# An attention layer in fp32 by split halves: another order of ScalarE's copies, K projected ahead of Q, and another way to K's norm on all partitions

## What was changed

ScalarE: the high parts of the probabilities come first in each head's step; the copy of K two heads ahead moves to the end of the step before, and V's second half moves from the end of the loop to behind the first two copies of the probabilities. VectorE takes V's second low part behind the second scores, and TensorE waits for it only before the third weighted product. K is projected before Q, and the last pair of the projection stage is taken out of the loop and interleaved with the first copies for attention. K's squares are summed over the partitions by one matmul with a matrix of ones, which leaves the sum in every partition at once; square root (ScalarE) and reciprocal (VectorE) are then taken on the 128x512 tile, where before four one-column sums, a root, a reciprocal, a product with the identity and a second matmul with ones were used.

```diff
             def load_qk(b, p):
-                load_w(0, use0(b, "project") + p, wq_v[:, :, bass.ds(p * W2, W2)])
-                load_w(1, use1(b, "project") + p, wk_v[:, :, bass.ds(p * W2, W2)])
+                load_w(0, use0(b, "project") + p, wk_v[:, :, bass.ds(p * W2, W2)])
+                load_w(1, use1(b, "project") + p, wq_v[:, :, bass.ds(p * W2, W2)])
...
@@ -406,13 +408,16 @@
                 if b:
                     pool.memset(ones, 1.0).then_inc(ones_ready, 1)
                 pool.wait_ge(acc_zero, b + 1)
-                with pool.Fori(0, PAIRS) as p:
+                def add_square(p, u):
+                    unit = 4 * (b * PAIRS + p) + u
+                    pool.wait_ge(squared, unit + 1)
+                    pool.wait_ge(sq_added, unit + 2)
+                    acc = slots[:, 4 + u // 2, :]
+                    nc.gpsimd.tensor_tensor(acc, acc, slots[:, 6 + u % 2, :], ALU.add).then_inc(sq_added, 1)
+
+                with pool.Fori(0, PAIRS - 1) as p:
                     for u in range(4):
-                        unit = 4 * (b * PAIRS + p) + u
-                        pool.wait_ge(squared, unit + 1)
-                        pool.wait_ge(sq_added, unit + 2)
-                        acc = slots[:, 4 + u // 2, :]
-                        nc.gpsimd.tensor_tensor(acc, acc, slots[:, 6 + u % 2, :], ALU.add).then_inc(sq_added, 1)
+                        add_square(p, u)
 
                 def k_low(h, hh, e):
                     pool.wait_ge(qk_hi_ready, 2 * h + 1)
@@ -433,14 +438,18 @@
                     if part:
                         op.then_inc(w_ready[0], 1)
 
+                add_square(PAIRS - 1, 0)
                 k_low(h0, 0, 0)
-                k_low(h0 + 1, 1, 1)
-                pool.wait_ge(rms_step, 4 * b + 4)
+                for u in range(1, 4):
+                    add_square(PAIRS - 1, u)
+                pool.wait_ge(rms_step, 3 * b + 3)
                 for c in range(TC):
                     neg_maxima(h0, 0, c)
+                k_low(h0 + 1, 1, 1)
                 with pool.Fori(0, PAIRS - 1) as p:
                     for e in range(2):
                         hh = 2 * p + e
+                        pool.wait_ge(p_ready, TC * (h0 + hh + 1))
                         k_low(h0 + hh + 2, hh + 2, e)
                         for c in range(TC):
                             neg_maxima(h0 + hh + 1, 1 - e, c)
...
 
                 wait_xT(act, b)
-                with act.Fori(0, PAIRS) as p:
+                def evict(p, u):
+                    unit = 4 * (b * PAIRS + p) + u
+                    hh = 2 * p + u % 2
+                    src = bank[4 + u][:, :]
+                    act.wait_ge(sq_added, unit + 1)
+                    act.wait_ge(proj_done, unit + 1)
+                    nc.scalar.activation(slots[:, 6 + u % 2, :], src, ACT.Square,
+                                         bias=(bk_c, bq_c)[u // 2][:, bass.ds(hh, 1)]).then_inc(squared, 1)
+                    if u < 2:
+                        nc.scalar.activation(ks[:, hh, :], src, ACT.Identity, bias=bk_c[:, bass.ds(hh, 1)])\
+                            .then_inc(proj_free, 1)
+                    else:
+                        nc.scalar.activation(qs[:, hh, :], src, ACT.Identity, bias=bqg[:, bass.ds(hh, 1)],
+                                             scale=gqk[:, bass.ds(hh, 1)]).then_inc(proj_free, 1)
+
+                with act.Fori(0, PAIRS - 1) as p:
                     for u in range(4):
-                        unit = 4 * (b * PAIRS + p) + u
-                        hh = 2 * p + u % 2
-                        src = bank[4 + u][:, :]
-                        act.wait_ge(sq_added, unit + 1)
-                        act.wait_ge(proj_done, unit + 1)
-                        nc.scalar.activation(slots[:, 6 + u % 2, :], src, ACT.Square,
-                                             bias=(bq_c, bk_c)[u // 2][:, bass.ds(hh, 1)]).then_inc(squared, 1)
-                        if u < 2:
-                            nc.scalar.activation(qs[:, hh, :], src, ACT.Identity, bias=bqg[:, bass.ds(hh, 1)],
-                                                 scale=gqk[:, bass.ds(hh, 1)]).then_inc(proj_free, 1)
-                        else:
-                            nc.scalar.activation(ks[:, hh, :], src, ACT.Identity, bias=bk_c[:, bass.ds(hh, 1)])\
-                                .then_inc(proj_free, 1)
+                        evict(p, u)
 
                 def qk_high(hh, e, i):
 
...
@@ -574,37 +586,42 @@
                     nc.scalar.activation(qs[:, hh, :], bank[O_BANK[e]][:, :], ACT.Identity,
                                          bias=bv_c[:, bass.ds(hh, 1)]).then_inc(o_free, 1)
 
-                act.wait_ge(proj_free, 4 * PAIRS * (b + 1) + 4)
+                act.wait_ge(proj_free, 4 * (PAIRS * (b + 1) - 1) + 4)
                 if b:
                     act.wait_ge(merged, TC * b)
-                for e in range(2):
-                    for i in range(2):
-                        qk_high(e, e, i)
+                qk_high(0, 0, 0)
+                evict(PAIRS - 1, 0)
+                qk_high(0, 0, 1)
+                evict(PAIRS - 1, 1)
+                qk_high(1, 1, 0)
+                evict(PAIRS - 1, 2)
+                act.wait_ge(rk_sum, b + 1)
+                act.wait_ge(eps_ready, 2)
+                nc.scalar.activation(rk_rows[:, :], bank[2][:, :], ACT.Sqrt, bias=eps[:, 0:1], scale=1.0 / INNER)\
+                    .then_inc(rk_root, 1)
+                evict(PAIRS - 1, 3)
                 act.wait_ge(rms_sum, b + 1)
-                act.wait_ge(eps_ready, 2)
-                nc.scalar.activation(rms[:, :], bank[3][:, 0:2 * TC], ACT.Sqrt, bias=eps[:, 0:1], scale=1.0 / INNER)\
+                nc.scalar.activation(rms[:, :], bank[4][:, 0:TC], ACT.Sqrt, bias=eps[:, 0:1], scale=1.0 / INNER)\
                     .then_inc(rms_step, 1)
 
-                nc.scalar.activation(carrier[:, 0:1], gk_c[:, 0:1], ACT.Exp)
-                v_high(PAIRS * b, 0)
-                act.wait_ge(rk_spread, b + 1)
-                nc.scalar.activation(rk_rows[:, :], bank[2][:, :], ACT.Copy).then_inc(rk_ready, 1)
+                nc.scalar.activation(table[:, :], gk_c[:, 0:1], ACT.Exp)
                 for c in range(TC):
                     exps(h0, 0, c)
-                v_high(PAIRS * b, 1)
+                v_high(PAIRS * b, 0)
+                qk_high(1, 1, 1)
+                qk_high(2, 0, 0)
 
                 def oT_high(hh, m, early=False):
                     nc.scalar.activation(oT_buffers(m, early)[0], qs[:, hh, :], ACT.Copy).then_inc(oT_hi_ready, 1)
 
-                def head_step(hh, e, last, next_pair=None):
+                def head_step(hh, e, last, pair, next_k=True):
 
                     h = h0 + hh
                     more = not (last and e)
-                    if not last:
-                        act.wait_ge(s_done, TC * (h + 1))
-                        qk_high(hh + 2, e, 0)
                     pT_high(h, 0)
                     pT_high(h, 1)
+                    if e == 0:
...
+                        v_high(pair, 1)
                     if last and not e:
 
                         act.wait_ge(v_done, 2 * PAIRS * (b + 1))
@@ -616,25 +633,29 @@
                     if more:
                         exps(h + 1, 1 - e, 1)
                     pT_high(h, 3)
-                    if next_pair is not None:
+                    if e and not last:
                         act.wait_ge(pT_used, TC * h + 4)
-                        v_high(next_pair, 0)
+                        v_high(pair + 1, 0)
                     if more:
                         exps(h + 1, 1 - e, 2)
                         exps(h + 1, 1 - e, 3)
                     if not last:
                         qk_high(hh + 2, e, 1)
                     store_o(h, e, hh)
+                    if next_k:
+                        act.wait_ge(s_done, TC * (h + 2))
+                        qk_high(hh + 3, 1 - e, 0)
                     if last and not e:
                         oT_high(2, 2, True)
                         oT_high(3, 3, True)
 
-                with act.Fori(0, PAIRS - 1) as p:
-                    head_step(2 * p, 0, False)
-                    head_step(2 * p + 1, 1, False, PAIRS * b + p + 1)
-                    v_high(PAIRS * b + p + 1, 1)
+                with act.Fori(0, PAIRS - 2) as p:
+                    for e in range(2):
+                        head_step(2 * p + e, e, False, PAIRS * b + p)
                 for e in range(2):
-                    head_step(HEADS - 2 + e, e, True)
+                    head_step(HEADS - 4 + e, e, False, PAIRS * (b + 1) - 2, e == 0)
+                for e in range(2):
+                    head_step(HEADS - 2 + e, e, True, PAIRS * (b + 1) - 1, False)
 
 
                 def oT_high_four(p):
...
@@ -852,25 +873,17 @@
                         split_slab(i, (use0, use1)[i](b, "project") + p)
 
 
-                dve.wait_ge(proj_done, 4 * PAIRS * (b + 1) - 2)
```

(85 more changed lines are left out.)

## What the kernel has to compute

```python
x = layernorm(x + attention(x))          # x: (2, 512, 512) fp32
x = layernorm(x + ffn(x))

def attention(x):
    q = rms_norm(x @ Wq + bq, gq)        # Wq, Wk, Wv: (512, 4096); the norm runs over all 4096 columns
    k = rms_norm(x @ Wk + bk, gk)
    v = x @ Wv + bv                      # 32 heads of 128
    p = softmax(q @ k.T / sqrt(128))     # per head, 512 x 512
    return (p @ v) @ Wo + bo             # Wo: (4096, 512)

def ffn(x):                              # gate, up, down with rank-16 additions
    return down(silu(gate(x)) * up(x))   # 512 -> 1376 -> 512
```

## Baseline

| | |
|---|---|
| time, median of 3 (lowest, highest) | 1415.74 us (1415.26, 1416.46) |
| the profiled execution: time, span | 1415.63 us, 1413.8 us |
| TensorE matmuls busy | 1391.4 us, 98% of the span |
| VectorE busy | 980.5 us, 69% |
| ScalarE busy | 782.7 us, 55% |
| GpSimd busy | 569.7 us, 40% |
| chain that ended last | TensorE 88%, VectorE 4%, issue 3%, ScalarE 2% |
| attention loop, batch 0 | about 206 to 513 us of the span |
| granted TensorE clock in it | full speed (2.4 GHz) |
| VectorE RECIPROCAL 128x2, mean of one | 161 ns |
| VectorE RECIPROCAL 128x8, mean of one | 191 ns |
| one K=128 matmul of 512 columns, start to start | 0.23 us |

### Its profile

How to read it: one execution, slowest core, us unless ns; L and a number is a source line. 1 busy time by engine, 2 the same in 40 slices (tenths; PEclk the granted TensorE clock), 3 DMA queues, 4 the chain that set the end, 5 groups by cost and what they waited for, 6 DMA issues and landing times.

```text
span 1413.8 us, 24700 instructions
## 1 busy us (share of the span) xinstructions
PE 1391.4 (98%) x7355; PEld 1177.6 (83%) x7355; DVE 980.5 (69%) x2194; ACT 782.7 (55%) x1479; POOL 569.7 (40%) x639
## 2 busy tenths in 40 slices
PE   8999999999999999999999999999999989999998
PEld 7888888888888888888888888888888878888886
DVE  5555568888888886675555688888888867554324
ACT  4444467777777762234444677777777622232222
POOL 4555543233333337645555432333233366322212
PEclk9999999999999999999999999999999999999999
DMA  4333310010011024333333100110110252412002
GB/s 136 99 94 96 97 31 17 29 30 30 15 30 30 15 75 142 103 119 104 89 104 89 30 25 20 30 30 15 30 30 15 79 166 89 162 36 65 12 0 90
DMA packets 74478, 88.12 MB, mean 62 GB/s; under 512 B 4977, under 2 KB 59969, under 8 KB 74449
## 3 DMA queue, kind: packets, MB, share of 16 engines
q1 hardware_dynamic: 73808, 85.66, 19.9%
q0 software_dynamic: 640, 2.10, 0.4%
HBM read 83.55 MB, written 4.19 MB: 62 GB/s over the span
## 4 chain that ended last, share of the span: by engine, by line
PE 88%; DVE 4%; issue 3%; ACT 2%; DMA 1%; ACTq 1%; SPq 0%; POOL 0%; DVEq 0%; POOLq 0%
PE bank L1056 23%; PE bank L1058 23%; PE bank L1057 23%; PE bank L1168 6%; PE bank L1148 4%; PE bank L1144 4%; PE bank L1143 4%; DVE pT_lo L899 2%; ACT pT_hi L563 1%; DMA w_stage<-wo 1%; ACT slots L557 0%; PE bank L1078 0%; DVE qk_hi L732 0%; DMA slots<-xT 0%; DVE w_lo L737 0%
## 5 line engine op out<-in xcount | busy, mean ns | idle before, releaser
L557 ACT ACTIVATE slots<-slots,neg_max,rq 128x512 f32<-128x512 f32 x256 | 208.6, 815 | 120.2 <-POOL neg_max L426 117.8
L415 POOL TENSOR_TENSOR slots<-slots 128x512 f32<-128x512 f32 x128 | 183.8, 1436 | 157.2 <-ACT slots L540 156.6
L899 DVE TENSOR_TENSOR pT_lo<-bank,pT_hi 128x512 fp32r<-128x512 f32 x256 | 176.0, 687 | 77.6 <-ACT pT_hi L563 77.6
L732 DVE CAST w_hi<-w_stage 128x512 fp32r<-128x512 f32 x224 | 100.3, 477 | 167.1 <-PE bank L1058 152.3
L1056 PE MATMUL bank<-xT_hi,w_hi 128*128 128x512 f32 x508 | 197.7, 389 | 0.5 <-DVE w_lo L737 0.5
L1058 PE MATMUL bank<-xT_hi,w_lo 128*128 128x512 f32 x508 | 197.6, 389 | 0.0
L1057 PE MATMUL bank<-xT_lo,w_hi 128*128 128x512 f32 x508 | 197.6, 389 | 0.0
L737 DVE TENSOR_TENSOR w_lo<-w_stage,w_hi 128x512 fp32r<-128x512 f32 x160 | 179.5, 1162 | 0.0
L881 DVE CUSTOM_DVE_ANT_0 slots<-bank,rk_rows 128x512 f32<-128x512 f32 x256 | 175.0, 685 | 0.0
L419 POOL TENSOR_TENSOR qk_lo<-ks,qk_hi 128x512 fp32r<-128x512 f32 x64 | 83.2, 1302 | 202.5 <-ACT qk_hi L551 202.5
L563 ACT ACTIVATE pT_hi<-bank 128x512 fp32r<-128x512 f32 x256 | 143.7, 588 | 33.7 <-PE bank L1168 33.4
(11 more groups left out here) (162 smaller groups left out, 3090.4 us busy)
## 6 DMA issues: line engine op xcount, KB each, us to landing
w_stage<-wq SPq DMA_DIRECT2D x32, 512.0 KB, 3.8
w_stage<-wk SPq DMA_DIRECT2D x32, 512.0 KB, 3.8
w_stage<-wv SPq DMA_DIRECT2D x32, 512.0 KB, 3.8
w_stage<-wo SPq DMA_DIRECT2D x32, 512.0 KB, 3.3
gu_stage<-gate_w SPq DMA_DIRECT2D x5, 512.0 KB, 4.0
gu_stage<-up_w SPq DMA_DIRECT2D x5, 512.0 KB, 5.0
wd<-down_w SPq DMA_DIRECT2D x1, 2560.0 KB, 12.6
slots<-xT SPq DMA_DIRECT2D x2, 1024.0 KB, 6.1
```

The source lines that it names most:

```text
L415: nc.gpsimd.tensor_tensor(acc, acc, slots[:, 6 + u % 2, :], ALU.add).then_inc(sq_added, 1)
L557: nc.scalar.activation(slots[:, s, :], slots[:, s, :], ACT.Exp, bias=neg_max[:, s:s + 1], scale=rq[:, c:c + 1], accum_out=row_sum[:, s:s + ...
L899: nc.vector.tensor_tensor(pT_lo[:, j % 2, :], bank[2 + j % 2][:, :], f(pT_hi[:, j % 2, :]), ALU.subtract).then_inc(pT_ready, 1)
```

## On the chip

Run time went down by 1.1%.

| | before | after |
|---|---|---|
| time, median (lowest, highest) | 1415.5 us (1413.29, 1416.46) | 1398.94 us (1398.44, 1399.45) |
| ratio, 95% interval | | 0.9885 (0.9868 to 0.9902) |
| span of the profiled execution | 1413.8 us | 1397.6 us |

The kernel before was timed again with the experiments, so it stands there with 1415.32 or 1414.8 us.

A forecast was written before the change was run, and what follows sets the result against it. The prediction took TensorE, busy 98% of the span, as the bound. From 1415.7 us it took 12.5 for the attention loop and 2 for the start of attention, giving 1401.2 us, range 1396 to 1409.

The forecast's parts named there:

- main mechanism: Attention loop, even heads: VectorE's late low part of the probabilities stops TensorE about 0.43 us per pair; moving two copies removes it.
- Two terms of the sum: Attention loop, 12.5 us saved; start of attention in both batches, 2 us saved.
- The low part can start 0.6 us earlier, more than the 0.43 us lost.: Attention loop, even heads: with V's second half and K's copy elsewhere, the probabilities' low part starts about 0.6 us earlier.
- 0.4 us x 31 even heads, 12.5 us.: Attention loop: 0.4 us saved in each of 31 even heads, 12.5 us in all.
- the strongest way to the other side: Attention loop: V's low part delays later low parts and normalisation, TensorE stops 0.5 us more per even head, 1431 us; slower 0.05.
- Net 1 us a batch: Between projections and attention: the new order's gain less what comes back is 1 us a batch, 2 us in all.
- The gross gain: Start of attention: projection and scores over K's reciprocal chain and four one-column sums dropped, about 2.5 us a batch.
- what comes back: Start of attention: partly hidden reciprocal, and late Q's sums, head 1's Q and exponentials, may give 1.5 us back.
- The reciprocal on the tile: Start of attention: reciprocal of 512 columns estimated at 2.7 us from those of two and eight columns, partly hidden.

## Looking back

### Why the prediction was right, and where it counted wrong

The prediction said 1401.2 us, range 1396 to 1409, faster by over 0.2% with 0.90; the kernel went from 1415.5 to 1398.94 us. Direction, range and main mechanism held. Two terms of the sum were mis-sized, with opposite signs: the attention loop by 0.7 us too much, the start of attention by 2.4 us too little. That the forecast came within 2.3 us owes something to this.

**The main cause.** TensorE was the bound, at 98% busy, and it stopped once in nearly every even head (the first of each pair) of the attention loop, because the low part of the transposed probabilities came late. In ScalarE's list two copies of about 0.6 us, V's second half and K two heads ahead, stood between TensorE's last V matmul and the copy of the probabilities. The change takes both away. An even head went from 10.61 to 10.17 us, the same as an odd one. The attention stage, from the first scores of head 1 to the transposes of the last head, gave 11.8 of the 16.2 us of span. With only the loop's new order on the old kernel the time was 1403.9 instead of 1415.3 us, and the stage gave the same. With everything but that order the time was 1411.4 us and even heads still took 10.6 us.

**"The low part can start 0.6 us earlier, more than the 0.43 us lost."** Right: it starts 1.27 us after the transposes instead of 1.85. And the runs make it sharper: either move alone does it. With K's copy moved alone the attention stage fell from 321.7 to 315.8 us, with V's half alone to 315.9, with both to 315.9. The delay on TensorE was 0.34 us past what it needed anyway, and 0.1 us of a slow first matmul behind the stop. Any one copy out of the way covers it, and the second buys slack that nothing uses.

**"0.4 us x 31 even heads, 12.5 us."** The size per head was right (0.44), the count was not. A batch has 16 even heads, and two of them have no such stop. One is head 0: from the first scores of head 1 to head 1's transposes it took 9.40 us before and 9.41 after. The other is the last even head, where no K is left to copy ahead: its weighted sum started 2.27 us after the transposes already in the kernel before. That leaves 14 heads in each batch, 28 in all, 12.3 us. The forecast's 12.5 (0.4 x 31 is 12.4) is so near only because its count was too high and its size rounded down. The last even head of a batch became slower, from 11.10 to 11.43 us. There VectorE has a low part of the output to do as well, and with V's low part now in the same stretch the third low part of the probabilities starts 5.59 us after the transposes, where it was 5.26; TensorE stops 0.5 us for it, of which 0.33 us are left at the end of the head. The same head took 11.06 us with K's copy moved alone, and 11.40 with V's half alone, so this loss is V's. 28 x 0.44 less 2 x 0.33 is 11.7 us, and 11.8 were measured. VectorE and TensorE, after:

```profile
504.97 0.69 DVE L918 TENSOR_TENSOR w_lo<-bank,w_hi 128x512 fp32r<-128x512 f32 x1
505.57 0.42 DVE L753 CAST w_hi<-w_stage 128x512 fp32r<-128x512 f32 x1
505.90 0.69 DVE L955 TENSOR_TENSOR xT_lo<-qs,xT_hi 128x512 fp32r<-128x512 f32 x1
506.51 0.69 DVE L912 TENSOR_TENSOR pT_lo<-bank,pT_hi 128x512 fp32r<-128x512 f32 x1
```

```profile
507.34 0.47 PE L1075 MATMUL bank<-pT_hi,w_hi 128*128 128x512 f32 x1 [0.34 <-DVE pT_lo L912]
```

This is what the forecast named as the strongest way to the other side (V's low part pushing the others past TensorE). It came true only in the one head where VectorE has an extra instruction.

**"Net 1 us a batch" at the start of attention.** This is the term that failed: the stretch from the end of the third unit of the last projection pair to the first scores of head 1 became 2.2 us shorter in each batch. The gross gain was set at 2.5 us and what comes back at 1.5. By starts in TensorE's timeline, the old start held stops of 1.04 us before K's spreading matmul, 0.97 us inside the transposes of head 0 and 0.2 us before K's sums, and K's four one-column sums of 0.8 us in all: 3.0 us. Of the new order only 0.42 us (before Q's sums) and 0.45 us (before the scores of head 1) come back: 0.87 us. The difference, 2.1 us, is the measured 2.2 within the reading. The stop inside the transposes of head 0, before, of which the idle column shows 0.59 us:

```profile
197.97 0.88 PE L1168 MATMUL bank<-ident,slots 128*128 128x128 f32 x6 [0.59 <-DVE slots L894]
```

The overestimate of the new cost came from counting the later exponentials and maxima against TensorE, while V's 5.7 us of matmuls (189.70 to 195.44 in the trace after), now all behind the first head's scores, cover them: VectorE's last instruction on the first head's probabilities ended at 195.19, and the transposes started at 195.44 without a stop.

**The reciprocal on the tile.** It was estimated at 2.7 us from reciprocals of two and eight columns, and took 3.35 us. It cost nothing because K goes first: its sum, root and reciprocal lie under the last projection unit and the first scores. With the sum put behind that unit the start of attention took 16.80 us instead of 14.90, so that part of the change is worth up to 1.9 us a batch; at least 0.9 us of those 1.9 came from VectorE and GpSimd working at the same time in the new phase, where VectorE's low part of Q took 1.59 us instead of 0.68.

**What stays open.** How the 2.2 us of the new start split between its pieces (fewer matmuls, scores ahead of V, K first) was not measured piece by piece beyond that one run.

### What to carry to other kernels

When the bounding engine stops for a short time at one place, look at the list of the engine that releases it: an item that others need later, standing in front of the one needed now, costs what it delays beyond the slack, not its own length, so moving one of two such items may give all there is. Work that was moved must be followed to the places where its new neighbours are densest (the last head here), and to the engines it now releases earlier. A slow instruction on a side engine (3.35 us of reciprocal) is free as long as the order puts enough independent work of the bounding engine over it.

### What the runs showed of the hardware

VectorE and GpSimd held each other up when both worked on tiles in SBUF. With V's half moved alone, VectorE's subtraction of two SBUF tiles took 1.76 us, where the same line takes 0.68 us in the loop; GpSimd's subtraction had started 0.32 us before it and ended 0.55 us before it. Two of VectorE's scalings of an SBUF tile took 1.80 us instead of 0.88 beside another of GpSimd's. VectorE's low parts of the probabilities, which read one operand from PSUM, kept 0.69 us under GpSimd's 1.29 us subtractions in the loop. The Trainium skill, "SBUF — State Buffer", section "Who interferes with whom", says that a VectorE instruction with two SBUF inputs contends with a GpSimd instruction that reads SBUF, and that the second to issue blocks until the first is done. The same list names scalings by a scalar among the operations that can take the port pair shared by the two engines, when their operands meet its conditions. The 1.76 us agrees: 1.21 us of waiting for GpSimd's end (199.10 less 197.89), and 0.55 us behind it, near the usual 0.68. GpSimd's own took 1.53 us instead of 1.29; it had started while VectorE was still scaling SBUF tiles (until 197.97). In the changed kernel the order was the other way round: VectorE's subtraction started first, at 195.71, and kept its 0.68 us, and GpSimd's, from 195.78, took 1.75 us instead of 1.29.

A reciprocal's cost per column is not the slope between small ones: from two to eight columns it grew by 30 ns (161 to 191), 5 ns a column, but 512 columns took 3.35 us, 6.3 ns for each column beyond the eighth.
